# Attention units one step further ahead, and side products ahead of the sums, in a decoder kernel

## What was changed

In the scan stage `add(u - 2)` goes from ahead of the side products to behind them. In both attention stages the scores are made two units ahead and in the odd half-steps, the transposes come one unit later, the products with the values one unit later, VectorE's `weigh` one unit later, and the weights have three buffers. The steps that finish a window come two half-steps later. The core of the diff (the last stage's; the cross stage's loops change in the same way):

```diff
# scan stage, TensorE
                 if 0 <= u + GN < UNITS:
                     replicate(u + GN)
-                if 0 <= u - 2 < UNITS:
-                    add(u - 2)
                 if q < PH:
                     if s == 3:
                         project(q)
...
                     if c + 1 < NCH and s >= 12:
                         enter(("x0", "x1", "z0", "z1")[s - 12], c + 1)
+                if 0 <= u - 2 < UNITS:
+                    add(u - 2)
# last stage
-        prob, probT, extraT = sb("prob", [P, 2, W + X]), sb("probt", [P, 2, W]), sb("extrat", [P, 2, X])
+        prob, probT, extraT = sb("prob", [P, 3, W + X]), sb("probt", [P, 2, W]), sb("extrat", [P, 2, X])
...
# TensorE
                 if s % 2 == 0:
-                    if 0 <= u < UNITS:
-                        turn(u)
-                    if 0 <= u + 1 < UNITS:
-                        score(u + 1)
-                elif 0 <= u - 1 < UNITS:
-                    weigh(u - 1)
+                    if 0 <= u - 1 < UNITS:
+                        turn(u - 1)
+                else:
+                    if 0 <= u + 2 < UNITS:
+                        score(u + 2)
+                    if 0 <= u - 2 < UNITS:
+                        weigh(u - 2)
                 if v >= 0:
-                    if s == 3:
+                    if s == 5:
                         mix_heads(v)
-                    if s == 5:
+                    if s == 7:
                         center(v)
-                    if s == 7:
+                    if s == 9:
                         mean(v)
# ScalarE
                 if s % 2 == 0:
-                    if u % 2 == 1 and 0 <= u // 2 - 1 < UNITS // 2:
-                        copy_mixed(u // 2 - 1)
-                    if 0 <= u < UNITS:
-                        copy_turned(u)
+                    if u % 2 == 0 and 0 <= u // 2 - 2 < UNITS // 2:
+                        copy_mixed(u // 2 - 2)
+                    if 0 <= u - 1 < UNITS:
+                        copy_turned(u - 1)
                 elif 0 <= u + 1 < UNITS:
                     exp(u + 1)
# VectorE
             def lower(u):
                 dve.wait_ge(scored, u + 1)
-                if u >= 2:
-                    dve.wait_ge(turned, u - 1)
+                if u >= 3:
+                    dve.wait_ge(turned, u - 2)
...
-                if s % 2 == 1 and 0 <= u + 1 < UNITS:
-                    weigh(u + 1)
+                if s % 2 == 1 and 0 <= u < UNITS:
+                    weigh(u)
```

More of the change, by code:

```diff
@@ L1632, in cross @@
         x1, x3 = sb("x1", [P, TOK]), sb("x3", [P, TOK])
-        prob, probT, keptT, top = sb("prob", [P, 2, CH]), sb("probt", [P, 2, CH]), sb("keptt", [P, 2, CH]), sb("top", [P, 2, 8])
+        prob, probT, keptT, top = sb("prob", [P, 3, CH]), sb("probt", [P, 2, CH]), sb("keptt", [P, 2, CH]), sb("top", [P, 2, 8])
         whole = sb("whole", [P, 2, 8])
@@ L1682, in turn @@
                 for c in range(4):
-                    ins = nc.tensor.transpose(k.ps[2][:, c * P:(c + 1) * P], prob[:, u % 2, c * P:(c + 1) * P], w["ident"])
+                    ins = nc.tensor.transpose(k.ps[2][:, c * P:(c + 1) * P], prob[:, u % 3, c * P:(c + 1) * P], w["ident"])
                 ins.then_inc(turned, 1)
@@ L1786, in _ @@
             pe.wait_ge(entered, NCH)
-            for ss in range(-NS, NS * (NW + 1) + 3):
+            for ss in range(-NS, NS * (NW + 1) + 5):
                 wi, s = divmod(ss, NS)
@@ L1790, in _ @@
                 if s % 2 == 0:
-                    if 0 <= u < UNITS:
-                        turn(u)
-                    if 0 <= u + 1 < UNITS:
-                        score(u + 1)
-                elif 0 <= u - 1 < UNITS:
-                    weigh(u - 1)
+                    if 0 <= u - 1 < UNITS:
[5 more added lines that the diff above has]
+                        weigh(u - 2)
                 if 0 <= v < NW:
-                    if s == 3:
+                    if s == 5:
                         mix_heads(v)
-                    if s == 5:
+                    if s == 7:
                         center_a("c1", v)
-                    if s == 7:
+                    if s == 9:
                         mean_a("m1", v)
[L1804 to L1807, removed]
+                    if s in (12, 13):
+                        hide(v, 2 * (s - 12))
+                        hide(v, 2 * (s - 12) + 1)
+                    if s == 14:
                         give(v)
[L1809 to L1812, removed]
+                if 0 <= v - 1 < NW:
+                    if s == 0:
+                        center_a("c2", v - 1)
+                    if s == 2:
+                        mean_a("m2", v - 1)
                 if 0 <= x - 1 < NW and s == 0:
@@ L1832, in exp @@
                 act.wait_ge(lowered, u + 1)
-                nc.scalar.activation(prob[:, u % 2, :], prob[:, u % 2, :], ACT.Exp, scale=SCALE).then_inc(expd, 1)
+                nc.scalar.activation(prob[:, u % 3, :], prob[:, u % 3, :], ACT.Exp, scale=SCALE).then_inc(expd, 1)
             def copy_turned(u):
@@ L1912, in _ @@
                 if 0 <= v < NW:
-                    if s == 6:
+                    if s == 8:
                         square_a("c1", v)
-                    if s == 8:
+                    if s == 10:
                         root_a("m1", v)
-                    if s == 11:
+                    if s == 13:
                         gelu(v)
[L1919 to L1922, removed]
+                if 0 <= v - 1 < NW:
+                    if s == 1:
+                        square_a("c2", v - 1)
+                    if s == 3:
+                        root_a("m2", v - 1)
                 if 0 <= x - 1 < NW and s == 0:
@@ L1961, in _ @@
                     mask(ss // 2)
-                if s == 5 and wi:
+                if s == 7 and wi:
                     rest(wi - 1)
@@ L1970, in lower @@
                 dve.wait_ge(scored, u + 1)
-                if u >= 2:
-                    dve.wait_ge(turned, u - 1)
+                if u >= 3:
+                    dve.wait_ge(turned, u - 2)
                 four = lambda a: a.rearrange("p (n g) -> p n g", n=2)
                 link(nc.vector.tensor_reduce(four(top[:, u % 2, :]), units, AX, ALU.max))
-                tt(prob[:, u % 2, :].rearrange("p (n g k) -> p n g k", n=2, k=SEQ), units,
+                tt(prob[:, u % 3, :].rearrange("p (n g k) -> p n g k", n=2, k=SEQ), units,
                    four(top[:, u % 2, :]).unsqueeze(3).to_broadcast([P, 2, 4, SEQ]), ALU.subtract).then_inc(lowered, 1)
@@ L1979, in weigh @@
                 dve.wait_ge(expd, u + 1)
-                link(nc.vector.tensor_reduce(whole[:, u % 2, :], groups(prob[:, u % 2, :]), AX, ALU.add))
+                link(nc.vector.tensor_reduce(whole[:, u % 2, :], groups(prob[:, u % 3, :]), AX, ALU.add))
                 link(nc.vector.reciprocal(whole[:, u % 2, :], whole[:, u % 2, :]))
-                tt(groups(prob[:, u % 2, :]), groups(prob[:, u % 2, :]), spread(whole[:, u % 2, :], SEQ), ALU.mult).then_inc(weighed, 1)
+                tt(groups(prob[:, u % 3, :]), groups(prob[:, u % 3, :]), spread(whole[:, u % 2, :], SEQ), ALU.mult).then_inc(weighed, 1)
             def add_heads(v):
@@ L2047, in _ @@
                 if 0 <= v < NW:
-                    if s == 4:
+                    if s == 6:
                         add_heads(v)
-                    if s == 9:
+                    if s == 11:
                         out_hidden(v)
-                    if s == 13:
+                    if s == 15:
                         add_rest(v)
-                if 0 <= v - 1 < NW and s == 2:
+                if 0 <= v - 1 < NW and s == 4:
                     out_stream(v - 1)
@@ L2179, in turn @@
                 for c in range(4):
-                    ins = nc.tensor.transpose(k.ps[2][:, c * P:(c + 1) * P], prob[:, u % 2, c * P:(c + 1) * P], w["ident"])
+                    ins = nc.tensor.transpose(k.ps[2][:, c * P:(c + 1) * P], prob[:, u % 3, c * P:(c + 1) * P], w["ident"])
                 if u % 2 == 0:
-                    ins = nc.tensor.transpose(extra_turned, prob[:, u % 2, W:], w["ident"])
+                    ins = nc.tensor.transpose(extra_turned, prob[:, u % 3, W:], w["ident"])
                 ins.then_inc(turned, 1)
@@ L2256, in exp @@
                 act.wait_ge(lowered, u + 1)
-                nc.scalar.activation(prob[:, u % 2, 0:n], prob[:, u % 2, 0:n], ACT.Exp, scale=SCALE).then_inc(expd, 1)
+                nc.scalar.activation(prob[:, u % 3, 0:n], prob[:, u % 3, 0:n], ACT.Exp, scale=SCALE).then_inc(expd, 1)
             def copy_turned(u):
@@ L2340, in lower @@
                 link(ins)
-                ins = tt(prob[:, u % 2, 0:W].rearrange("p (n g k) -> p n g k", n=2, k=SEQ), units,
+                ins = tt(prob[:, u % 3, 0:W].rearrange("p (n g k) -> p n g k", n=2, k=SEQ), units,
                          four(tops[:, 0:8]).unsqueeze(3).to_broadcast([P, 2, 4, SEQ]), ALU.subtract)
                 if u % 2 == 0:
```

(4 more changed lines are left out.)

## The computation

```python
# scan stage, each direction
def step(h, inp):
    dt_l, u_l, B_l, C_l = inp
    h = jnp.exp(dt_l[..., None] * A) * h + (dt_l * u_l)[..., None] * B_l[:, None, :]
    return (h, jnp.einsum('bdn,bn->bd', h, C_l))
...
# cross stage, twice
a = jax.nn.softmax(jnp.einsum('bhsd,bhtd->bhst', q, k) * D ** (-0.5), axis=-1)
if causal:
    a = a * mask
o = jnp.einsum('bhst,bhtd->bhsd', a, v)
x_out = x + o @ li1_w + li1_b
h = jax.nn.gelu(_ln(x_out, ln3_g, ln3_b) @ li2_w + li2_b, approximate=False)
return x_out + h @ li3_w + li3_b
...
# last stage
logits = jnp.einsum('bqhd,bkhd->bhqk', q * scale, k)
l = jnp.where(key_mask[:, None, None, :], logits, -jnp.inf)
a = jax.nn.softmax(l, axis=-1)
return jnp.einsum('bhqk,bkhd->bqhd', a, v)
```

## Baseline

| | before |
|---|---|
| median of 3 runs | 2323.57 us (2322.82 to 2327.44) |
| profiled execution, its own time | 2323.2 us |
| its span | 2321.4 us |
| mean granted TensorE clock (share of full speed) | 0.846 |
| TensorE matmul busy | 1839.8 us (79%) |
| VectorE busy | 1312.8 us (57%) |
| ScalarE busy | 1021.5 us (44%) |
| GpSimd busy | 733.1 us (32%) |
| first and last score product of the cross stage | 1453.1 and 1921.0 us |

### Profiler output for the unedited kernel

How to read it: one execution, slowest core, us unless ns; L and a number is a source line. 1 busy time by engine, 2 the same in 40 slices (tenths; PEclk the granted TensorE clock), 3 DMA queues, 4 the chain that set the end, 5 groups by cost and what they waited for, 6 DMA issues and landing times. The chain is left out here.

```text
span 2321.4 us, 35895 instructions
## 1 busy us (share of the span) xinstructions
PE 1839.8 (79%) x14362; PEld 1190.3 (51%) x14362; DVE 1312.8 (57%) x1725; ACT 1021.5 (44%) x1759; POOL 733.1 (32%) x464
## 2 busy tenths in 40 slices
PE   2798698689689688898888996788887887577766
PEld 1476367368358266676666681444443343134443
DVE  4643643554544487998989961655555551344453
ACT  5454545445445444554554532344444344022222
POOL 0155056057046155665667680122100000000000
PEclk9999699699699688998999996899889878556776
DMA  5000000000000100000000000000000000000000
GB/s 206 6 1 6 5 1 1 9 1 1 6 5 1 55 1 1 1 1 1 1 1 1 1 1 29 2 2 1 1 1 2 1 2 1 0 1 1 6 6 10
DMA packets 4846, 21.93 MB, mean 9 GB/s; under 512 B 656, under 2 KB 1808, under 8 KB 3216
## 3 DMA queue, kind: packets, MB, share of 16 engines
q1 hardware_dynamic: 4688, 19.63, 2.3%
HBM read 18.58 MB, written 1.05 MB: 8 GB/s over the span
## 5 line engine op out<-in xcount | busy, mean ns | idle before, releaser
L1468 POOL TENSOR_TENSOR mb_hc<-mb_st,mb_cr 128x1024 f32<-128x1024 f32 x128 | 315.5, 2473 | 211.3 <-DVE mb_st L1558 209.3
L1558 DVE TENSOR_TENSOR_SCAN mb_st<-mb_da,psum 128x1024 f32<-128x1024 f32 x128 | 290.2, 2278 | 44.6 <-PE psum L1247 26.6
L1271 PEld LDWEIGHTS psum<-mb_hc,pack_const 128*128 128x128 f32 x2048 | 268.0, 205 | 7.8 <-issue 4.3
L1271 PE MATMUL psum<-mb_hc,pack_const 128*128 128x128 f32 x2048 | 268.7, 288 | 0.0
L1130 POOL TENSOR_TENSOR ffn_hl<-ffn_h,ffn_hh 128x512 fp32r<-128x512 f32 x128 | 164.9, 1289 | 139.7 <-ACT ffn_hh L1034 139.4
L1247 PE MATMUL psum<-mb_dg,mb_dut 64*128 64x256 f32 x1024 | 153.6, 420 | 54.5 <-DVE mb_st L1558 51.0
L913 POOL TENSOR_TENSOR moe_hl<-moe_h,moe_hh 128x512 fp32r<-128x512 f32 x64 | 82.6, 1317 | 337.6 <-ACT moe_hh L902 337.6
L1075 DVE SCALAR_TENSOR_TENSOR ffn_h<-psum,pack_ffn,ffn_s 128x512 f32<-128x512 f32 x128 | 95.7, 750 | 156.1 <-ACT ffn_s L1044 151.2
L1384 ACT ACTIVATE mb_da<-mb_dt,decay 128x512 f32<-128x512 f32 x256 | 169.3, 711 | 0.1
L1247 PEld LDWEIGHTS psum<-mb_dg,mb_dut 64*128 64x128 f32 x1024 | 95.5, 196 | 104.8 <-issue 81.5
L1330 ACT ACTIVATE mb_cr<-psum 128x512 f32<-128x512 f32 x128 | 75.8, 592 | 147.8 <-PE psum L1256 147.4
(11 more groups left out here) (372 smaller groups left out, 3992.6 us busy)
## 6 DMA issues: line engine op xcount, KB each, us to landing
landed<-pack_experts_dram SPq DMA_DIRECT2D x8, 1024.0 KB, 8.1
pack_cross<-pack_cross_dram SPq DMA_DIRECT2D x1, 3086.0 KB, 10.2
pack_setup<-pack_setup_dram SPq DMA_DIRECT2D x1, 1313.0 KB, 6.6
Xin<-xT_dram SPq DMA_DIRECT2D x5, 256.0 KB, 2.7
pack_last<-pack_last_dram SPq DMA_DIRECT2D x1, 1088.5 KB, 5.5
out_dram<-tokens SPq DMA_DIRECT2D x4, 256.0 KB, 2.0
pack_mamba<-pack_mamba_dram SPq DMA_DIRECT2D x1, 894.0 KB, 8.9
pack_const<-pack_const_dram SPq DMA_DIRECT2D x1, 631.5 KB, 3.8
```

Source lines behind the costliest of these rows:

```text
L1271: ins = matmul(k.ps[6 + t][:, p * PAIR:(p + 1) * PAIR], w["ident"], parts[:, :, t, n, :], start=False, stop=i >= 2 * SLOTS - GN and n == G ...
L1468: nc.gpsimd.tensor_tensor(four(hC[:, u % STR, :]), four(st[:, u % STR, :]), by, ALU.mult).then_inc(read, 1)
L1558: nc.vector.tensor_tensor_scan(st[:, u % STR, :][:, way], a[:, way], x[:, way], 0.0, ALU.mult, ALU.add).then_inc(ran, 1)
```

## A guess before measuring

Where the change acts, in-order TensorE's waits on a serial chain were taken to set the pace. Last stage 40, cross 12 and scan 12 us sum to 64 off 2323.57: 2260 us, range 2205 to 2300.

## On the chip

New time over old: 0.9451, so faster.

| | before | after |
|---|---|---|
| median | 2323.39 us (2322.82 to 2327.44, 4 runs) | 2196.6 us (2192.7 to 2200.56, 4 runs) |
| ratio to before | | 0.9451 (95%: 0.9431 to 0.9471) |
| span of the profiled execution | 2321.4 us | 2190.9 us |
| mean granted TensorE clock | 0.846 | 0.853 |
| TensorE matmul busy | 1839.8 us (79%) | 1801.7 us (82%) |

The kernel became 127 us faster. The profiled execution of the kernel after is the fastest of its four, so that the two spans differ by 130.5 us. Where that came from is read by cutting both traces at the same instructions: the first product of the scan stage, of the cross stage, of the small similarity step between cross and last stage, and the first scores of the last stage.

What follows compares the result with a forecast made beforehand.

Steps and rivals of the forecast that it cites:

- 40 us for the last stage: Last stage: most of the transposes' 40 us and perhaps 10 of the projections' 57, less new waits of about 10.
- The scan stage's 12 us: Scan stage: about a third of VectorE's 26.7 and 7.0 us waits behind TensorE's side products comes back, 12 us.
- The cross stage's 12 us: Cross stage: net gain of 12 us, from the transposes' waits less ScalarE's two copies showing more.
- The transposes' wait of 40.1 us: Last stage: the transposes wait 40.1 us for the weighting; most of that was expected back.
- Perhaps 10 of the projections' 57 us: Last stage: projections wait 40.6 and 16.9 us, much for VectorE's copies after lowering; perhaps 10 us comes back.
- New waits of about 10: Last stage: new waits of about 10 us, taken off the gain.
- may rise: Last stage: the granted clock may rise with denser work and bring more; no size given.
- the 25 that were counted: Cross stage: transposes wait 17.4 us over the last two thirds of the units, about 25 us in all, part staying.
- The stretch that the prediction read: Scan stage: profile rows where VectorE sits 26.7 us before the six cuts and 7.0 before the rates.
- The way to a slower kernel that the prediction named: Cross stage: projections wait 1.5 us more for ScalarE in six of eight units, 72 us; 2335 us; slower 0.06.
- The stretch that it took for this stage: Cross stage: 50 us of profile with TensorE busy 43.72 us at clock 0.97, so much less to be had.

## Review

### Why the prediction was wrong

The prediction said 2260 us, 2205 to 2300; the time was 2196.6. Its direction was right, and in the last stage and the scan stage its mechanism was too. The largest of its three terms, 40 us for the last stage, was less than half of the 102.5 us that the stage gave. The scan stage's 12 us came as 21.0. The cross stage's 12 us came as 8.7, but in another way than foreseen, so that this number was luck.

The main cause of the outcome is the last stage, which went 102.5 us faster in its loop (295.9 to 193.4 us; with that stage alone put back, the kernel took 2295.4 us). Its scores are now made two units ahead, so that VectorE's lowering of a unit (the step that takes the maxima off the fresh scores) no longer waits for anything that TensorE does in the same half-step. In the old order TensorE's transposes and fresh scores, VectorE's lowering and copy, and TensorE's next projection follow one another in one ring, as VectorE takes the copy only behind the lowering. With the scores alone put back to one unit ahead the kernel took 2295.4 us, as much as with the whole stage undone. With the scores two units ahead, but the weighting, the transposes and the products with the values back at their old units, it took 2208.1 us: the place of the scores carries nearly nine tenths of the stage's gain.

The third buffer of the weights is there for a tie that the change itself brings. As the transposes come a unit later, a lowering with only two buffers waits for the transposes of its own half-step, and the ring closes again: with two buffers the kernel took 2287.8 us, and the projections waited 37.5 us in the loop, as before. With the transposes at their old units that tie does not bind, as those of the unit two before were over at least 3.2 us before each lowering began; that two buffers are enough there is read from the trace, and was not run.

Point by point:

- The transposes' wait of 40.1 us for the weighting in the last stage was to go almost entirely. It fell to 6.8 us.
- "Perhaps 10 of the projections' 57 us" was the first step that failed. In the loop their wait fell from 37.6 to 2.9 us, 34.7 us in place of 10. The prediction saw that VectorE's copies of the projected tiles stand behind the lowering, and that the lowering would run beside the transposes, but did not carry this on to the copies. In the changed trace the lowering begins 1.59 us before the transposes and the copy runs beside them. The other 19.9 us of those 57 lie ahead of the loop and are there after the change too.
- "New waits of about 10": the scores wait 7.7 us. That was right. In the terms of the sum the waits gave 33.3 + 34.7 - 7.7 = 60.3 us, where 40 were booked.
- The second step that failed is what the sum left out. The granted clock was named as something that "may rise", with no figure. It rose from 0.66 to 0.82 in the loop, and the same 2593 matmuls took 168.3 us instead of 209.1: 40.7 us, as much as the whole term. At the engine's two levels, 1.2 and 2.4 GHz, 0.66 is about a third of the time at the upper one and 0.82 about two thirds. The trace of the kernel before held the price: a group of four transposes took 0.66 us where the granted clock was 1.00 and 1.11 us where it was 0.50.

```profile
1763.76 0.66 PE L1683 MATMUL psum<-pack_const,ca_prob 128*128 128x128 f32 x4
...
1773.04 1.11 PE L1683 MATMUL psum<-pack_const,ca_prob 128*128 128x128 f32 x4 [2.68 <-DVE ca_prob L1982]
```

- In these runs the clock followed the order. With the scores one unit ahead again, or with two buffers, it was back at 0.63 and 0.65. With extra products that nothing reads, which raised it to 0.90 in the old order, the kernel only came down to 2298.9 us; those products cost time of their own, so what a high clock alone would give stays open (an estimate: 150.7 us of own matmuls with the 86.8 us of waits of before would be 58 us less than 295.9, where the change brought 102.5). The clock was high (0.82 to 0.90) in the loops in which TensorE stood without a matmul for 25 to 47 us, and low (0.63 to 0.66) in those with 74 to 87 us. The Trainium skill, page "TensorE: Matmul & The Clock Gate", Part 1, says that "the default state is throttled, and activity releases the throttle". These two groups of loops agree with it.
- Scan stage: 12 us were foreseen, 21.0 came. The mechanism was right, side products no longer behind the sums. VectorE's waits for them fell from 51.1 to 28.8 us over the whole stage. The stretch that the prediction read began after two of the eight cuts, so it had 33.7 of the 51.1 us, and it took a third where 44% came back.
- Cross stage: 12 us were foreseen, 8.7 came, and not by the sum that was made. The transposes gave back 17.9 us of the 25 that were counted. Against that, the waits of the three projections for ScalarE's copies rose from 25.8 to 50.8 us, and the scores wait 8.7 us where they had waited for nothing. Those three projections, the scores and the transposes together wait 7.4 us more than before. The gain came from the products that finish a window or prepare its inputs, which the prediction did not name; those that center a finished window waited 10.4 us for VectorE before and 0.8 after. The way to a slower kernel that the prediction named, projections waiting for ScalarE, is thus real, and with 25.0 us about a third of the 72 that it feared. The stretch that it took for this stage was also the densest of the stage's stretches of 50 us: it had a granted clock of 0.97, while the whole stage before had 0.85 and 107.8 us without a matmul.

### What to carry to other kernels

Find the product that closes a ring of waits, move it ahead, and then look at what the move ties anew. Here the scores two units ahead opened the ring; making the weights a unit later tied the lowering to the transposes through the buffers, and without a third buffer 91 us of the stage's 99 were gone again. A wait can also be passed on: a copy that stands on an in-order engine behind a step that waits becomes early when that step's wait goes, so its gain belongs in the sum (here 34.7 us). And where TensorE's granted clock is low in a stage full of waits, price the removal of a wait twice, once as the wait and once as TensorE's own work at the higher clock: here it was 61.8 and 40.7 us.

### What the runs showed of the hardware

- In the last stage TensorE with one and the same set of 2593 matmuls was busy for 209.1, 168.3, 216.7 and 215.2 us, at granted clocks of 0.66, 0.82, 0.63 and 0.65. With the scores one unit ahead again and with two buffers TensorE stood without a matmul for a little less time than in the kernel before (79.5 and 73.8 us against 86.8), and the clock was still lower. Part of that is that matmuls at the lower clock fill more of the time.
- What the loops with the low clock (0.63 to 0.66) have in common is many long single waits: each has 23 to 26 stretches of over 2 us without a matmul. The loops at 0.82 to 0.90 have 1 to 3. Whether it is the length of the single waits that decides, and not their sum, was not tested by itself.
- 238 products that nothing reads, 72.4 us of them, placed in waits of TensorE, made a kernel 1.0% faster (ratio 0.9898, 0.9872 to 0.9925): the granted clock of that stage rose from 0.66 to 0.90, and its own matmuls took 150.7 us instead of 209.1.
